# Eight experts for one panel without routing, placed between the routed groups, and expert weights loaded over 128 partitions

## The chip, the core and the metric

The kernel runs on one core of one Trainium2 chip. The metric is device time in microseconds (us) of one execution, from launch to end. A core has a matrix engine (PE, with its weight loads counted as PEld), a vector engine (DVE), an activation engine (ACT), a general engine (POOL) and a queue engine (SP) that issues transfers. ACT and POOL issue transfers too. Engines run their own instruction streams in order and meet through semaphores.

## What is computed

Two rounds of graph attention plus feed-forward over 4096 nodes of 128 features. The second feed-forward is a mixture of 8 experts, of which each node uses the best 2.

```python
x = x + L0_gnn(layernorm(x), adj)      # attention over a 4096x4096 adjacency
x = x + L0_ffn(layernorm(x))           # one 128x128 linear layer
x = x + L1_gnn(layernorm(x), adj)      # attention again
x = x + L1_ffn(layernorm(x))           # mixture of experts:

gate_logits = x_flat @ Wg + bg + bias
topk_vals, topk_idx = top_k(gate_logits, 2)
topk_w = softmax(topk_vals)
combine = (one_hot(topk_idx, 8) * topk_w[..., None]).sum(axis=1)
h = relu(einsum('td,edh->teh', x_flat, W1) + b1)      # hidden width 256
y = einsum('teh,ehd->ted', h, W2) + b2
out = einsum('ted,te->td', y, combine)
```

## The kernel before

**Tiling.** The 4096 nodes are 32 tiles of 128, and 8 panels of 4 tiles (512 nodes). `node_stage(layer)` does the linear parts, `attention_stage(layer)` the attention. In the attention stage an outer loop runs over the panels `w` whose rows are computed and an inner loop over the 8 panels `j` that they attend to. For each pair DVE and ACT make gates from a broadcast row `s1_row` (L241, L249), DVE cuts the adjacency mask with them (L1171, L1190) and PE multiplies 64 times 258 columns (L1283). Panel `w`'s sums are drained by ACT (`drain_sums`, L1328), added on POOL (`add`, L1480 to L1486) and finished on DVE (`finish`, L1104).

**Queues in the second attention.** The SP queue brings the row of each panel (`next_row`, L1055), one panel ahead. The bytes of masks already used (panels 1 and 2) become the expert weights. With row 4 SP waits for `row_zero`, which POOL gives after a memset in its iteration `w` = 3 (L1530), and then issues three loads: `W1_in` without its last row (L1060, 127 partitions), the bias row (L1061), and `W1_last`, the last row broadcast to 127 partitions (L1062). The row of panel 5 stands behind them on the same queue. In its iteration `w` = 4 POOL waits for these loads and subtracts `W1_last` from `W1_in` (L1536, four instructions, semaphore `W1_less`), and then computes the factors of the norm (`norm_factors`, L438 to L443), for which ACT's `norm_parts` (L461) waits at the end of the panel. `W2_in` is loaded with row 5 (L1067). ACT and POOL split the weights into high and low halves (`split_part`, `low_of_weights` L1524) at `w` = 5 and 6.

**Routing.** While panels go on, finished panels are normed, gated (`gate_panel`), ranked per expert (`count`, `ranks`, `place`) and scattered by POOL into a table `xs` in HBM, sorted by expert (`send`, L570, 8 indirect transfers per panel). Part 0 is panels 0 to 4, part 1 panels 5 to 7. A part's table has tiles of 128 rows: 48 in part 0 and 32 in part 1, 20 groups of 4 tiles.

**The expert stage** (`moe_stage`) starts when the last sums are there. For each group `g`: PE turns the rows (`turn_rows`, L1655, 8 transposes), ACT copies them out (`turned`, L1735), PE computes the hidden layer (`hidden`, L1676, 24 matmuls of 128 columns, weights found through registers), ACT and DVE make high and low halves of the result (`high` L1742, `low` L1786), PE goes down (`down`, L1692 and L1697, 28 matmuls, with the next group's register loads in `columns_of`), ACT copies the result (`results`, L1747) and POOL scatters it to its nodes in HBM (`give_back`, L1632, 4 indirect transfers). PE's order in iteration `g` is hidden(g), turn_rows(g+1), down(g-1). POOL's order is send(5), give_back(0), give_back(1), send(6), give_back(2), give_back(3), send(7), give_back(4) to give_back(19). `ranks` of panel 5 runs behind hidden(0). When a part's results have landed SP reads them back (`results(part)`, L1608, one transfer per panel) and DVE adds them with their weights (`combine`, L1823, 8 instructions per panel). ACT stores panels 0 to 4, SP panels 5 to 7 (L1592).

Of the kernel before, what the change touches and what calls it, by code (L numbers as in the profile page):

```python
# [77 lines left out]
TILE_BASE = (0, PART_TILES[0])  # L78
SLOT_TILES = sum(PART_TILES)
ROWS_KEPT = 3  # L80
SLOT_GROUPS = SLOT_TILES // SUB
GROUPS_FIRST = PART_TILES[0] // SUB

# [13 lines left out]
def gnn_moe_kernel(nc, x, adj, W0, a0, Wf, bf, W1, a1, Wg, bg, gbias, We1, be1, We2, be2, out):  # L97
# [6 lines left out]
    with ExitStack() as ctx:  # L104
# [899 lines left out]
        def attention_stage(layer):  # L1004
# [18 lines left out]
            if layer == 1:  # L1023
# [4 lines left out]
                experts_loaded = stage_sem(L + "experts_loaded")  # L1028
# [3 lines left out]
                row_zero = stage_sem(L + "row_zero")  # L1032
# [16 lines left out]
            def _(sp):  # L1049
                def next_row(w):  # L1050
# [5 lines left out]
                    if layer == 1 and w == 4:  # L1056

                        by_row = We1.rearrange("e d h -> d e h")
                        sp.wait_ge(row_zero, 1)
                        sp.dma_start(W1_in[0:LAST_F], by_row[0:LAST_F]).then_inc(experts_loaded, 16)  # L1060
                        sp.dma_start(W1_in[LAST_F:F], be1.rearrange("(o e) h -> o e h", o=1)).then_inc(experts_loaded, 16)  # L1061
                        sp.dma_start(W1_last[0:LAST_F], by_row[LAST_F:F].to_broadcast((LAST_F, E, HID)))\  # L1062
                            .then_inc(experts_loaded, 16)
                    if layer == 1 and w == 5:
                        sp.wait_ge(W1_less, SUB)
                        for h in range(2):
                            sp.dma_start(W2_in.rearrange("p (e b) f -> p e b f", e=E)[:, 4 * h:4 * h + 4],  # L1067
                                         We2.rearrange("e (b p) f -> p e b f", b=HB)[:, 4 * h:4 * h + 4])\
                                .then_inc(experts_loaded, 16)
# [295 lines left out]
            def split_part(act, w, q):  # L1365

                if w in (5, 6):
# [3 lines left out]
                    act.wait_ge(experts_loaded, 16 * (3, 5)[w - 5])  # L1371
                    if w == 5:
                        act.wait_ge(W1_less, SUB)
# [97 lines left out]
            def _(pool):  # L1471
# [40 lines left out]
                else:  # L1512
                    constants(pool)
                    for w in range(1, PANELS):
# [32 lines left out]
        def moe_stage(acc_out, weights_low, table_chain):  # L1547
# [32 lines left out]

            def part_of(g):
                return int(g >= GROUPS_FIRST)

# [3 lines left out]
            def store(eng, part):  # L1587
                xv = X[:].rearrange("p (c s) f -> p c (s f)", s=SUB)
                for c in PART_PANELS[part]:
# [76 lines left out]
            def tensor(pe):  # L1666
# [15 lines left out]
                def down(g, ahead):  # L1682
                    at_col = at_cols[g]
                    pe.wait_ge(h_low, HB * g + HB)
                    if g:
                        pe.wait_ge(y_in, g)
# [209 lines left out]
```

## Time and profile before

| | |
|---|---|
| median of 3 runs | 806.19 us (805.05 to 806.84) |
| the profiled execution | 806.34 us |
| its span, first to last instruction | 804.4 us |
| PE busy in the span | 619.9 us (77%) |
| DVE | 569.5 us (71%) |
| ACT | 460.6 us (57%) |
| POOL | 359.5 us (45%) |
| mean granted clock of PE | 0.905 |
| matrix products of the attention, L1283 | 460.7 us, 4048 instructions |
| indirect transfers issued by POOL, L570 and L1632 | 143.7 us, 144 instructions |

A busy share is a mean over stages with different limits, so the table only says where to look. The chain of work that ended last says which engine or transfer set the time in each stage, the waits say who stood idle for whom, and a busy time by stretches compares like stretches with each other.

### The profile page before, as it was taken

What the parts mean: (1) busy time and instruction counts of PE and PEld (TensorE: products, weight loads), DVE (VectorE), ACT (ScalarE), POOL (GpSimd) and SP (SyncE); (2) the same over time, 40 slices, a digit from 0 to 9 for tenths busy, and PEclk for the clock granted to TensorE, in tenths of its full rate; (3) what the DMA queues carried; (4) which work ended last, traced back from release to release, by engine and by line L of the source; (5) the groups of instructions that cost most, each with busy time, mean ns of one, the idle gap of its engine ahead of it and who ended that gap; (6) DMA issues with size and microseconds to landing.
All of it is one profiled execution on the core that took longest, in us unless ns stands there. A gap on an engine that the chain in (4) does not pass through costs nothing.

```text
span 804.4 us, 17246 instructions
## 1 busy us (share of the span) xinstructions
PE 619.9 (77%) x5815; PEld 530.8 (66%) x5815; DVE 569.5 (71%) x1395; ACT 460.6 (57%) x729; POOL 359.5 (45%) x470
## 2 busy tenths in 40 slices
PE   4537899999999979579999992007999989979700
PEld 3426788888888868468888882005887877767500
DVE  4869888989989768898787880014989976623613
ACT  3858977877877634767757650005778456545300
POOL 2324544535533213225125560016676527777771
PEclk9859999999999998799999997556999999989955
DMA  9956698899896000004000010002100144243534
GB/s 159 82 53 56 63 88 74 78 94 77 80 96 58 5 0 1 15 1 67 15 1 26 31 51 24 24 32 73 34 25 5 55 103 127 78 123 91 201 98 134
DMA packets 51060, 50.23 MB, mean 62 GB/s; under 512 B 7927, under 2 KB 43831, under 8 KB 50999
## 3 DMA queue, kind: packets, MB, share of 16 engines
q0 software_dynamic: 23040, 26.26, 28.1%
q1 hardware_dynamic: 27000, 21.87, 11.0%
q10 hardware_dynamic: 960, 1.31, 0.6%
q8 instruction: 35, 0.57, 0.3%
q14 instruction: 25, 0.20, 0.1%
HBM read 85.90 MB, written 13.85 MB: 124 GB/s over the span
## 4 chain that ended last, share of the span: by engine, by line
PE 19%; POOL 10%; DVE 8%; DMA 7%; issue 5%; SPq 5%; ACT 3%; POOLq 0%; DVEq 0%; ACTq 0%
PE PS L1283 13%; POOL ys L1632 8%; DMA mask<-in_L_ffn_W 6%; SPq L1061 5%; PE PS L1676 2%; PE PS L1697 2%; DVE work L241 1%; ACT work L249 1%; DVE work L1171 1%; DVE work L1137 1%; POOL xs L570 1%; ACT work L1328 1%; DVE work L1190 1%; DVE X L1823 1%; POOL mask L1536 1%
## 5 line engine op out<-in xcount | busy, mean ns | idle before, releaser
L1283 PE MATMUL PS<-V,work 128*128 128x258 f16 x4048 | 460.7, 275 | 93.3 <-DVE work L1190 60.7
L1283 PEld LDWEIGHTS PS<-V,work 128*128 128x128 fp8e4 x4048 | 394.5, 98 | 156.9 <-issue 101.0
L249 ACT ACTIVATE work<-s_row,s_big 128x512 uint8<-128x512 f32 (+1 forms) x254 | 201.6, 863 | 117.3 <-DMA s_row<-s_rows 59.7
L241 DVE TENSOR_SCALAR work<-s_row,neg_s 128x512 uint8<-128x512 f32 (+1 forms) x258 | 166.7, 648 | 55.8 <-DMA s_row<-s_rows 54.3
L1171 DVE TENSOR_TENSOR work<-mask,work 128x512 uint32<-128x512 uint32 x128 | 93.3, 729 | 54.2 <-PE PS L1283 29.9
L206 POOL DMA_DIRECT2D raw<-in_adj x128 | 70.5, 554 | 79.7 <-DVE turned L215 59.0
L1190 DVE TENSOR_TENSOR work<-mask,work 128x512 uint32<-128x512 uint32 x126 | 93.7, 743 | 0.1
L570 POOL DMA_INDIRECT xs<-mask x64 | 65.2, 1019 | 33.0 <-issue 17.4
L1480 POOL TENSOR_TENSOR work<-work 128x258 f32<-128x258 f32 x56 | 44.1, 795 | 66.5 <-ACT work L1328 66.2
L224 ACT ACTIVATE mask<-turned 128x2048 uint16 (+2 forms) x36 | 61.7, 1714 | 19.1 <-DVE turned L215 19.1
L1328 ACT ACTIVATE work<-PS,AC 128x258 f32<-128x258 f32 x128 | 51.8, 473 | 30.0 <-PE PS L1283 26.3
L1786 DVE SCALAR_TENSOR_TENSOR mask<-PS,mask 128x512 f16<-128x512 f32 x40 | 27.0, 688 | 41.7 <-ACT mask L1742 41.3
L1491 POOL TENSOR_TENSOR work<-work,V 128x516 f32<-128x516 f32 x16 | 22.2, 1393 | 62.9 <-ACT V L1362 62.9
L1676 PE MATMUL PS<-s_row,mask 128*128 128x128 f16 x480 | 44.7, 227 | 1.1 <-ACT s_row L1735 1.1
L1632 POOL DMA_INDIRECT ys<-work,mask x40 | 39.3, 984 | 12.2 <-issue 12.2
L1632 POOL DMA_INDIRECT ys<-mask x40 | 39.2, 981 | 12.2 <-issue 11.9
L1697 PE MATMUL PS<-mask 128*128 x480 | 44.3, 227 | 0.0
L215 DVE STREAM_TRANSPOSE turned<-raw 128x1024 uint32<-128x1024 uint32 x32 | 39.6, 1237 | 6.2 <-DMA raw<-in_adj 6.1
L1676 PEld LDWEIGHTS PS<-s_row,mask 128*128 x480 | 33.8, 98 | 10.9 <-issue 2.2
L1823 DVE SCALAR_TENSOR_TENSOR X<-V,mask,X 128x128 f32<-128x128 f32 x64 | 17.8, 347 | 31.3 <-DMA V<-ys 31.0
L1697 PEld LDWEIGHTS PS<-mask 128*128 128x128 f16 x480 | 33.6, 100 | 5.6 <-issue 0.3
L1536 POOL TENSOR_TENSOR mask<-mask 128x512 f32<-128x512 f32 x4 | 5.8, 1464 | 61.7 <-DMA mask<-in_L_ffn_W 61.7
(209 smaller groups left out, 619.4 us busy)
## 6 DMA issues: line engine op xcount, KB each, us to landing
raw<-in_adj POOLq DMA_DIRECT2D x128, 128.0 KB, 6.7
mask<-xs SPq DMA_DIRECT2D x80, 64.5 KB, 1.9
V<-ys SPq DMA_DIRECT2D x8, 512.0 KB, 4.6
s_row<-s_rows SPq DMA_DIRECT2D x14, 256.0 KB, 6.5
X<-in_x SPq DMA_DIRECT2D x8, 256.0 KB, 4.9
mask<-in_L_ffn_W SPq DMA_DIRECT2D x2, 1016.0 KB
out_x<-X ACTq DMA_DIRECT2D x20, 64.0 KB
xs<-raw SPq DMA_DIRECT2D x2, 516.0 KB
```

Of the source, the lines that this page charges most:

```text
L206: pool.dma_start(raw[32 * g:32 * g + 32, n % 2], adj_g[w, n, g], max_dma_last_dim=4096)\
L224: part = nc.scalar.mul(mask[:, w, panels.start:panels.stop, 4 * P * n:4 * P * n + 4 * P].bitcast(U16), turned[:].rearrange("p c i -> p (c ...
L241: last = nc.vector.tensor_scalar(gate8[j % 2][:, :, s], s1_row[:, w % 2, :], neg_s2[:, SUB * j + s:SUB * j + s + 1], float(ONE_BYTE), ALU. ...
L249: last = nc.scalar.activation(gate8[j % 2][:, :, s], s1_row[:, w % 2, :], ACT.Relu, scale=BIG, bias=s2_big[:, SUB * j + s:SUB * j + s + 1])
L570: nc.gpsimd.indirect_dma_start(out=xs[:, :], out_offset=bass.IndirectOffsetOnAxis(ap=slots[:, v, n:n + 1], axis=0), in_=xrow[:, v % ROWS_K ...
L1171: nc.vector.tensor_tensor(m1, adj_w, gate8[j % 2].rearrange("p i s -> p (i s)").bitcast(U32), ALU.bitwise_and).then_inc(m1_ready, 1)
L1190: nc.vector.tensor_tensor(m2, adj_w, m1, ALU.bitwise_xor).then_inc(masks_ready, 1)
L1283: last = nc.tensor.matmul(acc(ib, m), lhs[:, s, ib * P:ib * P + P], V[m][:, SUB * j + s, :], start=(j == 0 and s == 0), stop=(j == PANELS ...
L1328: last = nc.scalar.activation(scaled[ib % 2][:, m, :], acc(ib, m), ACT.Identity, scale=AC[:, m, bass.ds(w * SUB + ib, 1)])
L1632: nc.gpsimd.indirect_dma_start(out=ys[:, :], out_offset=bass.IndirectOffsetOnAxis(ap=row_to[:, SUB * g + s:SUB * g + s + 1], axis=0), in_= ...
L1676: last = nc.tensor.matmul(PS[:, bank, s * P:s * P + P], W1_p[:, w_part, bass.ds(at_col[s] + b * P, P)], xT[g % 2][:, x_part, s * P:s * P + P],
L1697: last = nc.tensor.matmul(PS[:, 5, s * F:s * F + F], hid[g % 2][:, h_part, b, s * P:s * P + P], W2_p[:, w_part, bass.ds(at_col[s] + b * P, ...
```

## The change

1. Panel 7 is no longer routed. Part 1 is panels 5 and 6. Panel 7's 512 nodes go through all 8 experts; the outputs are weighted by `comb`, which is zero for experts not chosen.
2. The work of the expert stage is a list of units, `UNITS`: groups 0 to 17, and one unit for each expert of panel 7 (negative numbers). A unit of panel 7 has no transposes, 6 hidden matmuls of 512 columns with fixed addresses, 28 down matmuls with fixed addresses, and 4 DVE instructions that add its output from PSUM to X (`combine_all`) in place of ACT's copy and POOL's scatter. From unit 8 on, the outputs alternate between two PSUM banks.
3. A part's table has one tile less: 47 and 23 tiles. Groups 11 and 17 have 3 tiles.
4. `W1_in` is loaded over 128 partitions, `W1_last` is broadcast to 128, both as soon as panel 2's masks are used; the memset and `row_zero` go. The bias row is loaded after the subtraction.
5. `ranks` of panel 5 comes ahead of hidden(0). The table of part 1 is made after `place` of panel 6, at group 4 in place of 7. `send` of panel 6 stands ahead of give_back(3). Panels 0 to 4 are combined at units 21 to 25, and ACT stores panels 0 to 4 and 7.

```diff
-PART_PANELS = (range(FIRST), range(FIRST, PANELS))
+PART_PANELS = (range(FIRST), range(FIRST, PANELS - 1))
-PART_TILES = tuple(2 * len(r) * SUB + E for r in PART_PANELS)
+PART_TILES = tuple(2 * len(r) * SUB + E - 1 for r in PART_PANELS)
+A_BACK = (21, 22, 23, 24, 25)
+UNITS = (0, 1, 2, 3, 4, 5, 6, 7, -1, 8, -2, 9, -3, 10, -4, 11, 12, 13, -5, 14, 15, -6, 16, 17, -7, -8)
...
                         by_row = We1.rearrange("e d h -> d e h")
-                        sp.wait_ge(row_zero, 1)
-                        sp.dma_start(W1_in[0:LAST_F], by_row[0:LAST_F]).then_inc(experts_loaded, 16)
-                        sp.dma_start(W1_in[LAST_F:F], be1.rearrange("(o e) h -> o e h", o=1)).then_inc(experts_loaded, 16)
-                        sp.dma_start(W1_last[0:LAST_F], by_row[LAST_F:F].to_broadcast((LAST_F, E, HID)))\
-                            .then_inc(experts_loaded, 16)
+                        sp.wait_ge(masks_ready, PANELS * 3)
+                        sp.dma_start(W1_in, by_row).then_inc(W1_loaded, 16)
+                        sp.dma_start(W1_last, by_row[LAST_F:F].to_broadcast((P, E, HID))).then_inc(W1_loaded, 16)
                     if layer == 1 and w == 5:
                         sp.wait_ge(W1_less, SUB)
+                        sp.dma_start(W1_in[LAST_F:F], be1.rearrange("(o e) h -> o e h", o=1)).then_inc(W1_loaded, 16)
...
-                        if w == 3:
-                            pool.wait_ge(masks_ready, PANELS * 3)
-                            pool.wait_ge(summed_ready, w)
-                            nc.gpsimd.memset(W1_last[96:P], 0.0).then_inc(row_zero, 1)
-                            pool.wait_ge(row_zero, 1)
                         if w == 4:
-                            pool.wait_ge(experts_loaded, 16 * 3)
+                            pool.wait_ge(W1_loaded, 16 * 2)
...
             def gpsimd(pool):
                 send(pool, FIRST)
                 for g in range(SLOT_GROUPS):
-                    if g in (2, 4):
-                        send(pool, FIRST + g // 2)
+                    if g == 3:
+                        send(pool, FIRST + 1)
                     give_back(g)
...
+                        if g < 0:
+                            col = (-1 - g) * HID + b * P
                             for n, (x_part, w_part) in enumerate(PARTS):
+                                last = nc.tensor.matmul(PS[:, bank, :], W1_p[:, w_part, col:col + P],
+                                                        xTf[:, x_part].rearrange("p s q -> p (s q)"),
                                                         start=(n == 0), stop=(n == len(PARTS) - 1))
...
+                pe.wait_ge(acc_out, 4 * PANELS + 3)
+                ranks(pe, FIRST, lambda a, b: PS[:, 5, a:b])
+                for u, g in enumerate(UNITS):
+                    hidden(u)
+                    if 0 <= g < SLOT_GROUPS - 1:
                         turn_rows(pe, g + 1)
+                    if u == 0:
                         columns_of(1)
                     else:
+                        down(u - 1, UNITS[u + 1] if u + 1 < len(UNITS) else -1)
...
+            def combine_all(u):
+                e = -1 - UNITS[u]
+                dve.wait_ge(y_done, u + 1)
+                if e:
+                    dve.wait_ge(yd_in, e)
+                for s in range(SUB):
+                    t = TILES - SUB + s
+                    last = nc.vector.scalar_tensor_tensor(X[:, t, :], PS[:, y_bank(u), s * F:s * F + F],
+                                                          comb[:, s, e:e + 1], X[:, t, :], ALU.mult, ALU.add)
+                last.then_inc(yd_in, 1)
...
+                    if u and UNITS[u - 1] < 0:
+                        combine_all(u - 1)
                     if g in batches:
                         destinations(*batches[g])
-                for c in range(2, PANELS):
+                    if u in A_BACK:
+                        combine(A_BACK.index(u))
+                combine_all(len(UNITS) - 1)
+                for c in PART_PANELS[1]:
                     combine(c)
```

## Rows read from the trace of the kernel before

**Rows 1.** The page's chain that ended last, shares of the span by line.
```profile
PE PS L1283 13%; POOL ys L1632 8%; DMA mask<-in_L_ffn_W 6%; SPq L1061 5%; PE PS L1676 2%; PE PS L1697 2%; DVE work L241 1%; ACT work L249 1%; DVE work L1171 1%; DVE work L1137 1%; POOL xs L570 1%; ACT work L1328 1%; DVE work L1190 1%; DVE X L1823 1%; POOL mask L1536 1%
```

**Rows 2.** Panels 3, 4, 5 by stretch: us, engine busy (count), PE clock, DMA share, GB/s.
```profile
436.18:466.37 30.19, 29.43 (x287) 25.59 (x284) 24.75 (x67) 18.82 (x34) 18.78 (x23) 1.00 0.10 32
466.37:560.11 93.74, 33.80 (x287) 27.99 (x284) 26.18 (x67) 19.12 (x34) 23.91 (x27) 0.67 0.13 41
560.11:591.65 31.54, 29.72 (x289) 25.60 (x287) 28.55 (x67) 23.19 (x41) 19.56 (x25) 1.00 0.08 26
```

**Rows 3.** Waits, 432 to 560 us: us in total, times, longest.
```profile
POOL mask L1536 <- DMA mask<-in_L_ffn_W: 61.7, 1, 61.7
...
PE PS L1283 <- DVE work L1190: 54.5, 1, 54.5
```

**Rows 4.** Timeline of SP's queue around the weight loads: start us, us, instruction.
```profile
423.45 0.34 SPq L1055 DMA_DIRECT2D s_row<-s_rows  x1
...
449.50 0.27 SPq L1060 DMA_DIRECT2D mask<-in_L_ffn_W  x1
449.82 40.52 SPq L1061 DMA_DIRECT2D mask<-in_L_ffn_b  x1
490.38 0.25 SPq L1062 DMA_DIRECT2D mask<-in_L_ffn_W  x1
```

**Rows 5.** Busy time by stretch: inside the stall, and while W2 loads.
```profile
500.00:532.00 32.00, 0.00 (x0) 0.00 (x0) 0.00 (x0) 0.00 (x0) 0.00 (x0) 0.50 0.07 24
...
545.40:551.50 6.10, 3.95 (x22) 2.69 (x20) 1.91 (x4) 3.53 (x7) 3.30 (x7) 0.75 0.76 215
```

**Rows 6.** Timeline: POOL's subtraction, and a DVE gate beside POOL's weight halves.
```profile
539.58 5.75 POOL L1536 TENSOR_TENSOR mask<-mask 128x512 f32<-128x512 f32 x4 [61.75 <-DMA mask<-in_L_ffn_W]
...
568.99 2.94 DVE L241 TENSOR_SCALAR work<-s_row,neg_s 128x512 uint8<-128x512 f32 x1
```

**Rows 7.** Timeline of PE in the expert stage: groups 0, 8, 12, 14 and 15.
```profile
651.12 2.32 PE L1676 MATMUL PS<-s_row,mask 128*128 128x128 f16 x24 [0.42 <-ACT s_row L1735]
...
691.54 2.31 PE L1676 MATMUL PS<-s_row,mask 128*128 128x128 f16 x24
...
713.71 1.03 PE L1655 MATMUL PS<-raw,mask 128*128 128x128 f16 x8 [4.79 <-DMA mask<-xs]
...
726.98 2.17 PE L1676 MATMUL PS<-s_row,mask 128*128 128x128 f16 x24
729.02 0.61 PE L1655 MATMUL PS<-raw,mask 128*128 128x128 f16 x8
729.46 0.22 PE L1692 MATMUL PS<-raw,mask 128*128 128x128 f16 x1
...
731.99 2.27 PE L1676 MATMUL PS<-s_row,mask 128*128 128x128 f16 x24
```

**Rows 8.** Timeline of PE in the attention: matmuls of 258 columns without a gap.
```profile
439.82 22.07 PE L1283 MATMUL PS<-V,work 128*128 128x258 f16 x199
```

**Rows 9.** Timeline of POOL: first and last of 104 indirect transfers of the expert stage.
```profile
656.17 1.02 POOL L570 DMA_INDIRECT xs<-mask  x1 [14.08 <-DVE mask L562]
...
788.45 0.97 POOL L1632 DMA_INDIRECT ys<-work,mask  x1 [0.30 <-issue]
```

**Rows 10.** Timeline: the last drains, DVE's place of panel 5.
```profile
650.76 1.58 ACT L1328 ACTIVATE work<-PS,AC 128x258 f32<-128x258 f32 x4
...
655.11 0.19 DVE L551 TENSOR_TENSOR mask<-mask,raw 128x32 f32<-128x32 f32 x1 [3.67 <-ACT mask L545]
```

**Rows 11.** Costs of one: ACT's high, DVE's low, DVE's sum from PSUM (ns min/median/max).
```profile
L1742 ACT ACTIVATE mask<-PS 128x512 f16<-128x512 f32 x40 | 23.6, 596 | 16.6 <-PE PS L1676 16.1 <-issue 0.5
...
L1786 DVE SCALAR_TENSOR_TENSOR mask<-PS,mask 128x512 f16<-128x512 f32 x40 | 27.0, 688 | 41.7 <-ACT mask L1742 41.3
...
L921 DVE SCALAR_TENSOR_TENSOR X<-PS,rstd,X x64: 333/343/352, 21.5 to 321.6; 128x128 f32<-128x128 f32 x64
```

**Rows 12.** Timeline of DVE: the last combines, panels 5 to 7.
```profile
794.14 6.77 DVE L1823 SCALAR_TENSOR_TENSOR X<-V,mask,X 128x128 f32<-128x128 f32 x24 [27.19 <-DMA V<-ys]
```

More of the change, by code:

```diff
@@ L1679, in hidden @@
                                                         start=(n == 0), stop=(n == len(PARTS) - 1))
-                        last.then_inc(h_done, 1)
[L1682 to L1686, printed above, removed]
-                    for s in range(SUB):
-                        if s == 2 and ahead < SLOT_GROUPS:
+                        else:
+                            for s in range(tiles_of(g)):
+                                for n, (x_part, w_part) in enumerate(PARTS):
+                                    last = nc.tensor.matmul(PS[:, bank, s * P:s * P + P],
+                                                            W1_p[:, w_part, bass.ds(at_cols[g][s] + b * P, P)],
+                                                            xT[g % 2][:, x_part, s * P:s * P + P],
+                                                            start=(n == 0), stop=(n == len(PARTS) - 1))
@@ L1689, in down @@
+                        last.then_inc(h_done, 1)
+                def down(u, ahead):
+                    g = UNITS[u]
+                    bank = y_bank(u)
+                    pe.wait_ge(h_low, HB * u + HB)
+                    if u:
+                        wait_y_read(pe, u)
+                    else:
+                        pe.wait_ge(ranks_in, FIRST + 1)
+                    for s in range(tiles_of(g) if g >= 0 else SUB):
+                        if s == 2 and ahead >= 0:
                             if ahead == GROUPS_FIRST:
@@ L1745, in results, with high @@
-                def results(g):
-                    act.wait_ge(y_done, g + 1)
-                    nc.scalar.copy(flat(y_rows(g)), PS[:, 5, :]).then_inc(y_in, 1)
-                def exp_of(n):
-                    act.wait_ge(w_arg, n + 1)
-                    cols = slice(SUB * PART_PANELS[n].start, SUB * PART_PANELS[n].stop)
+                def high(u, b):
+                    act.wait_ge(h_done, HB * u + b + 1)
+                    if b == 0 and u >= 2:
+                        act.wait_ge(y_done, u - 1)
+                    nc.scalar.activation(hid[u % 2][:, 0, b, :], PS[:, 1 + 2 * (u % 2) + b, :], ACT.Relu)\
+                        .then_inc(h_high, 1)
@@ L1752, in exp_of, with results @@
+                def results(u):
+                    if UNITS[u] >= 0:
+                        act.wait_ge(y_done, u + 1)
+                        nc.scalar.copy(flat(y_rows(UNITS[u])), PS[:, y_bank(u), :]).then_inc(y_in, 1)
+                def exp_of(part):
+                    act.wait_ge(w_arg, 2 - part)
+                    cols = share_of(part)
                     nc.scalar.activation(wts[:, 1, cols], wts[:, 0, cols], ACT.Exp).then_inc(w_exp, 1)
-                for g in range(SLOT_GROUPS):
+                ranks_out(act, FIRST, PS[:, 5, 0:(SUB + 1) * E])
```

200 lines of the change are left out of this document (113 added, 87 removed).

## Prediction

> **What bounds the kernel now.** I read the chain of work that ended last first, because it says which stage has which limit. After the matrix products of the attention (13%) it names three things that should not be there: POOL's scatters to `ys` (8%), the weight transfers (6%), and SP's issue of the bias row (5%) [rows 1]. So there are two places to look at.
>
> The first is the weight load. The busy time by panel shows it: panel 3 takes 30.19 us and panel 5 takes 31.54, but panel 4 takes 93.74 with the same number of instructions on PE [rows 2]. The waits name the chain: POOL waits 61.7 us for the weights, PE 54.5 us for masks [rows 3]. SP's queue says why. Row 4 goes out at 423.45; the load of `W1_in` at 449.50; the bias row's issue then occupies SP for 40.52 us, and only at 490.38 does `W1_last` go out, with row 5 behind it [rows 4]. POOL gets its weights at 539.58 [rows 6], 49.2 us later. Inside the stall the transfer engines are busy to 0.07 and move 24 GB/s; while `W2_in` loads, over 128 partitions, it is 0.76 and 215 GB/s [rows 5]. 0.07 is about one of 16 engines.
>
> The second is the expert stage. POOL issues 104 indirect transfers from 656.17 to 788.45 [rows 9], (788.45 - 656.17) / 103 = 1.284 us each, almost without a pause. PE needs 5.01 us for a group (731.99 - 726.98) [rows 7], 4 scatters of POOL take 5.14, and POOL has 24 sends besides. So POOL is the bound and PE runs ahead of it.
>
> **Weights over 128 partitions.** SP may now issue both loads once panel 2's masks are cut, so between row 4 (423.45) and 436.18, when panel 3 is past its first masks [rows 2, 4]. Two loads of 1.05 MB at 215 GB/s take 10 us (an estimate from [rows 5]). POOL is free for the subtraction at 539.58 - 61.75 = 477.83 [rows 6], so at least 41 us cover it; the cover is gone under 50 GB/s. Row 5 goes out behind 10 us of loads, not 90, long before its gates. The memset goes too; it was beside other work. The bias row now waits for the subtraction on SP, with `W2_in` and row 6 behind it, and nobody needs any of these before panel 5's middle.
>
> What is late next is POOL: 5.75 us of subtraction now lie between its sends and `norm_factors`, under the last masks of panel 4. ACT's `norm_parts`, and behind it the gate of panel 5, wait for that, some 2 to 3 us; PE has the masks of one `j` in hand. Panel 5 already has four POOL operations of this kind and takes 31.54, so I take 31.5 for panel 4. Gain 93.74 - 31.5 = **62.2 us**, bounds 93.74 - 30.19 = 63.6 and, if all 5.75 us reach PE, 57.8.
>
> A row speaks for a price here: a DVE gate beside POOL's weight halves took 2.94 us [rows 6]. The Trainium skill's page "SBUF — State Buffer", section "Who interferes with whom", says that DVE and GpSimd share a port pair which is an exclusive lock, held for the whole instruction, while the other fully blocks. By that rule DVE would lose the whole subtraction and the gain would be 57.8. The trace agrees on the single instruction; panel 5, where it happens too, is only 1.35 us longer than panel 3, so I keep 62.2.
>
> **The expert stage.** I lay it out on the clock of before, as if it began where it does now; all of it then moves by the 62.2 us.
>
> *PE.* `ranks` of panel 5 now comes ahead of hidden(0) and waits for the third drain: two of four instructions from 650.76, so 651.55 [rows 10], and about 0.4 us for the ranks. hidden(0) starts at 651.95 in place of 651.12, and what stood at 691.54 (iteration 8) stands at 692.4 [rows 7].
> From a plain group: hidden 2.04 us (726.98 to 729.02), transposes 0.44, down with its register loads 2.53 (729.46 to 731.99) [rows 7]. A unit of panel 7 does not occur in the trace. Its six hidden matmuls of 512 columns cost by column 22.07 / 199 x 512 / 258 = 0.220 us each [rows 8], 1.32 together. Its 28 down matmuls have fixed addresses, as the transposes have: 0.44 / 8 = 0.055 each, 1.54. So 2.86 us; the upper bound is a whole group's 5.01. A group with its unit takes 7.87.
> Iterations 8 to 15 are four such pairs: 692.4 + 31.5 = 723.9. From there, with hidden(u) + transposes + down(u - 1) and 1.9 for the three tiles of group 11: iteration 16 ends at 728.3, 17 at 733.3, 18 at 737.2, 19 at 741.2, 20 at 746.2 (group 14 done), 21 at 750.1, 22 at 754.1, 23 at 758.7 (group 16 done). Group 17 is done 1.32 + 1.9 later, at 761.9. The stall of 4.79 us in front of group 12 [rows 7] goes: part 1 now ends with panel 6, whose send ends with POOL's 28th instruction (653.6 + 28 x 1.284 = 689.6, below) and not, as panel 7's, with its 40th (656.17 + 40 x 1.284 = 707.5).
>
> *Does PE wait within this?* Between the end of a group's hidden and its down lie 0.44 + 1.54 + 1.32 = 3.3 us; high and low need 0.60 + 0.69 [rows 11] and their latencies. Each unit adds 4 sums from PSUM on DVE, 1.4 us [rows 11], in the time in which PE goes on to the next hidden. From unit 21 on DVE also has a `combine` of 6.77 / 3 = 2.26 us per unit [rows 12]. From its first low of unit 21, at about 747.6, it then has 10 lows, 5 combines and 3 times 4 sums, 6.9 + 11.3 + 4.1 = 22.3 us, so it is done at about 770, before it is wanted again at 772.7 (below). I take no stall.
>
> *POOL.* DVE's place of panel 5 waits for ACT's copy of the ranks and begins at 655.11 now [rows 10]; with ranks ahead of hidden(0) this is some 2.6 us earlier, so the first send starts at 653.6. POOL has 16 sends and 70 scatters, 86 instead of 104. Alone it would start the last at 653.6 + 85 x 1.284 = 762.7. But it meets PE: 71 instructions bring it to 744.8, and group 14 is there only at 746.2 + 0.6 (ACT's copy). Then 746.8, 751.9, 757.1; group 16 is copied at 759.3, so POOL goes on to 764.4, and the last of group 17's three starts at 767.0. That is 788.45 - 767.0 = 21.5 us earlier, the bound by POOL alone 25.8.
>
> *End.* From the last scatter to the first combine of part 1 it is 794.14 - 788.45 = 5.69 us as before; then 16 combines in place of 24, 4.51 instead of 6.77 [rows 9, 12]; from there 3.5 us of stores to the end of the span (804.4). Panel 7's own sums end about 770 and its store goes out from ACT beside this. 767.0 + 5.69 + 4.51 + 3.5 = 780.7: **23.7 us** gained.
>
> **Sum.** The span of the profiled execution falls from 804.4 to 804.4 - 62.2 - 23.7 = 718.5; with the 1.9 us around the span (806.34 - 804.4) 720.4, and 0.15 less on the scale of the median (806.19). I say **720**.
>
> **Rivals.**
> *Units cost what a group costs.* The added units might be held by register-free issue that is no faster than the rest, or by the way from hidden through ACT and DVE, since a unit is short. For it: 7 units stand ahead of the end of group 17, and DVE is at its fullest there. Against it: the transposes run at 0.055. Price 7 x (5.01 - 2.86) = 15 us, time 735. PE would then be the bound of the whole stage and POOL would pause between scatters.
> *The loads stay slow.* If 128 partitions still go to one engine, the loads take 40.5 + 49.2 = 89.7 us from between 423.45 and 436.18, so the weights come between 513 and 526 in place of 539.58: gain 14 to 26 in place of 62.2, time 756 to 768. Against it: `W2_in` has 128 partitions and moved at 215 GB/s. This would be the case in which the change does not do what it says. The Trainium skill's page "DMA: Bandwidth & Descriptors", section "Why a DMA increments its semaphore by 16 and not by 1", says that the number of engines is the largest divisor up to 16 of the outermost dimensions, 1 for 127 partitions; by that rule this rival falls, and the rate inside the stall agrees.
> *Slower than before.* The broadcast of one row to 128 partitions reads the same 8 KB over and over; with 127 it was the slower of the two, 49.2 against 40.5. It stands ahead of row 5. If it got worse, the panel would wait longer than now. With 23.7 us gained later, the point is weights that come after 539.58 + 23.7 = 563.3, which is 127 us or more for the two loads, under 17 GB/s; at 150 us it would be 829. Only a load slower than the one-engine rate does that.
> *POOL alone bounds.* If units are cheaper than I have them, the last scatter starts at 762.7 and the time is 716; this is the forecast's own lower end.
>
> **Chances.** The forecast with its own bounds (714 to 728): 0.76. Units at a group's price, 728 to 738: 0.15. Slow loads, 750 to 770: 0.05. Slower than before: 0.02. Anything else: 0.02. The range takes in the forecast and the first rival: low is 716 less the 1.4 us by which panel 4 could be shorter, high is 735 and a little: 714 to 737. A measurement of this kernel tells about 0.2% from no change, 1.6 us; faster 0.97, same 0.01, slower 0.02.
>
> **What would show it.** Panel 4's stretch at 30 to 33 us, with no PE idle for DVE's masks and the clock at 1.00; both weight loads done within about 20 us of row 4; the bias row's issue short. In the expert stage 86 indirect transfers, the first some 2.5 us nearer to the last drain; a pair of group and unit at 7.9 us on PE; no wait for part 1's rows; POOL pausing only from group 14 on, by 2 us each at groups 14 and 16. I am wrong if panel 4 keeps more than 36 us, if a pair takes 9 us or more, or if the last combine waits for DVE's own work and not for the read back.

## The result and the profile after

The changed kernel takes **719.79 us** (median of 4 runs, 718.43 to 720.62); the kernel before, run beside it, takes 806.52 us (805.05 to 807.22, 4 runs). The ratio is **0.8925, with a 95% interval of 0.8906 to 0.8944**. The span of the profiled execution is 717.6 us in place of 804.4. The forecast was 720.

The first view is the chain of work that ended last, first by engine and then by line.

```profile
PE 35%; DVE 8%; issue 4%; ACT 4%; POOL 1%; DMA 1%; POOLq 0%; DVEq 0%; ACTq 0%
PE PS L1286 21%; PE PS L1737 5%; PE PS L1711 5%; DVE work L245 2%; DVE work L1174 1%; ACT work L253 1%; DVE work L1140 1%; ACT work L1331 1%; DVE work L1193 1%; PE PS L1705 1%; POOL ys L1653 1%; PE PS L1680 1%; PE PS L1731 1%; PE PS L1313 1
```

Of the three entries that should not have been in the chain of before [rows 1], the weight transfers and SP's issue are gone. POOL's scatters went from 8% to 1%, and the expert stage's matmuls (L1737, L1711) stand in their place. It would be easy to read from this that PE bounds the expert stage now; further down this turns out to be wrong.

The panels show where the attention got shorter (same columns as [rows 2], panels 3, 4 and 5 of after).

```profile
436.15:466.34 30.19, 29.44 (x287) 25.59 (x284) 24.05 (x67) 18.93 (x34) 16.84 (x22) 1.00 0.10 29
466.34:501.33 34.99, 31.07 (x287) 26.27 (x284) 28.52 (x67) 19.00 (x34) 22.38 (x26) 0.95 0.18 54
501.33:532.35 31.02, 29.76 (x287) 25.48 (x284) 28.17 (x67) 23.24 (x42) 21.56 (x26) 1.00 0.08 27
```

Panel 4 fell from 93.74 to 34.99 us, 58.75 less. It did not fall to the 31.5 of the forecast, and its mean clock is 0.95. SP's timeline answers [rows 4]: both weight loads are issued one right behind the other, 3.1 us behind row 4 and within 1.0 us (426.49 to 427.51), row 5 follows 30.2 us behind row 4, one panel later, and the bias row occupies SP for 0.25 us in place of 40.52.

```profile
423.42 0.34 SPq L1059 DMA_DIRECT2D s_row<-s_rows  x1
426.49 0.39 SPq L1064 DMA_DIRECT2D mask<-in_L_ffn_W  x1
426.93 0.58 SPq L1065 DMA_DIRECT2D mask<-in_L_ffn_W  x1
453.61 0.36 SPq L1059 DMA_DIRECT2D s_row<-s_rows  x1
482.81 0.25 SPq L1068 DMA_DIRECT2D mask<-in_L_ffn_b  x1
```

What is left in panel 4 above its neighbours stands in the timelines of three engines (start us, us, instruction, idle before it and its releaser; cut together here in order of time).

```profile
469.77 11.73 PE L1286 MATMUL PS<-V,work 128*128 128x258 f16 x105
...
477.84 4.94 POOL L1535 TENSOR_TENSOR mask<-mask 128x512 f32<-128x512 f32 x4
...
478.00 4.81 DVE L429 TENSOR_SCALAR mask<-mask 128x4 f32<-128x4 f32 x1
...
484.66 12.20 PE L1286 MATMUL PS<-V,work 128*128 128x258 f16 x96 [3.17 <-DVE work L1193]
484.97 0.28 POOL L442 TENSOR_SCALAR mask<-mask 128x4 f32<-128x4 f32 x1 [2.20 <-DVE mask L437]
```

POOL no longer waits for weights: its four subtractions start at 477.84, as the forecast had it (477.83). But VectorE's instruction of line 429, on 128 x 4 numbers, lasts 4.81 us; where nothing stands beside it the same one takes 0.17. It ends when POOL's run of four ends (477.84 + 4.94 = 482.78; 478.00 + 4.81 = 482.81). The masks behind it are late, and PE idles for 3.17 us. The first of the norm factors (L442) starts at 484.97, when this pause of PE is over.

In the expert stage the rows that answer [rows 9, 12] are these (POOL, DVE).

```profile
594.33 1.02 POOL L574 DMA_INDIRECT xs<-mask  x1 [11.38 <-DVE mask L566]
...
691.60 0.97 POOL L1653 DMA_INDIRECT ys<-work,mask  x1 [0.30 <-ACT work L1789]
...
703.49 0.97 POOL L1653 DMA_INDIRECT ys<-work,mask  x1 [0.30 <-issue]
...
701.72 1.11 DVE L1883 SCALAR_TENSOR_TENSOR X<-PS,mask,X 128x128 f32<-128x128 f32 x4
709.66 4.54 DVE L1893 SCALAR_TENSOR_TENSOR X<-V,mask,X 128x128 f32<-128x128 f32 x16 [6.83 <-DMA V<-ys]
```

POOL issues 86 indirect transfers, (703.49 - 594.33) / 85 = 1.284 us each, the pitch of before, and no gap in between is longer than the 0.30 us or 0.31 that always stands there. The chain joins POOL at the scatter of 691.60 because ACT's copy happened to land last in front of it, yet the gap there is 0.30 like the others: a releaser named with an idle time no longer than the usual one is no wait. So from the first send on POOL works without a break, and PE is not the bound.

**The account.** PE's first row transposes of the stage start at 590.01 instead of 649.21, so the attention gave 59.2 us. From there to the last scatter it is 113.5 us instead of 139.2, which is 25.8 less, and from the last scatter to the end of the span 14.1 instead of 15.9, 1.8 less. Together 86.8, the difference of the spans. The 25.8 are POOL's two savings: 18 transfers fewer at 1.284 us are 23.1, and its first transfer comes 2.6 us nearer to the transposes (4.32 us behind them instead of 6.96).

### The profile page after: what moved, and what is told of

It reads as the page before. It is cut to its first block, busy times and chain, and to the rows that moved or that the text cites. A ratio compares the mean times of both kernels' runs of the same rounds, so it can differ in the third digit from the quotient of the medians.

```text
span 717.6 us, 17380 instructions
## 1 busy us (share of the span) xinstructions
PE 619.5 (86%) x5932; PEld 531.2 (74%) x5932; DVE 582.1 (81%) x1415; ACT 464.8 (65%) x736; POOL 340.8 (47%) x451
## 4 chain that ended last, share of the span: by engine, by line
PE 35%; DVE 8%; issue 4%; ACT 4%; POOL 1%; DMA 1%; POOLq 0%; DVEq 0%; ACTq 0%
PE PS L1286 21%; PE PS L1737 5%; PE PS L1711 5%; DVE work L245 2%; DVE work L1174 1%; ACT work L253 1%; DVE work L1140 1%; ACT work L1331 1%; DVE work L1193 1%; PE PS L1705 1%; POOL ys L1653 1%; PE PS L1680 1%; PE PS L1731 1%; PE PS L1313 1%; DVE X L1893 1%
## 5 line engine op out<-in xcount | busy, mean ns | idle before, releaser
L245 DVE TENSOR_SCALAR work<-s_row,neg_s 128x512 uint8<-128x512 f32 (+1 forms) x258 | 163.8, 637 | 1.5 <-ACT s_row L900 1.5
L574 POOL DMA_INDIRECT xs<-mask x56 | 58.0, 1036 | 27.9 <-issue 15.2
L1830 DVE SCALAR_TENSOR_TENSOR mask<-PS,mask 128x512 f16<-128x512 f32 x52 | 34.9, 689 | 27.1 <-ACT mask L1783 26.4
L1737 PE MATMUL PS<-mask 128*128 (+1 forms) x612 | 48.3, 220 | 0.1
L1783 ACT ACTIVATE mask<-PS 128x512 f16<-128x512 f32 x52 | 30.8, 597 | 20.2 <-PE PS L1711 15.4
L1737 PEld LDWEIGHTS PS<-mask 128*128 128x128 f16 x612 | 39.9, 97 | 4.5 <-issue 0.4
L1653 POOL DMA_INDIRECT ys<-mask x36 | 35.0, 971 | 11.0 <-issue 10.4
L1711 PE MATMUL PS<-s_row,mask 128*128 128x128 f16 x420 | 38.0, 224 | 0.9 <-ACT s_row L1776 0.8
L1653 POOL DMA_INDIRECT ys<-work,mask x34 | 33.6, 990 | 10.4 <-issue 9.4
L1711 PEld LDWEIGHTS PS<-s_row,mask 128*128 x420 | 28.7, 97 | 8.5 <-issue 1.5
L1365 ACT ACTIVATE V<-work 128x516 f16<-128x516 f32 x32 | 20.0, 641 | 21.5 <-DVE work L1140 21.5
```

The costliest lines, as they stand in the source:

```text
L245: last = nc.vector.tensor_scalar(gate8[j % 2][:, :, s], s1_row[:, w % 2, :], neg_s2[:, SUB * j + s:SUB * j + s + 1], float(ONE_BYTE), ALU. ...
L574: nc.gpsimd.indirect_dma_start(out=xs[:, :], out_offset=bass.IndirectOffsetOnAxis(ap=slots[:, v, n:n + 1], axis=0), in_=xrow[:, v % ROWS_K ...
L1653: nc.gpsimd.indirect_dma_start(out=ys[:, :], out_offset=bass.IndirectOffsetOnAxis(ap=row_to[:, SUB * g + s:SUB * g + s + 1], axis=0), in_= ...
L1711: last = nc.tensor.matmul(PS[:, bank, s * P:s * P + P], W1_p[:, w_part, bass.ds(at_cols[g][s] + b * P, P)], xT[g % 2][:, x_part, s * P:s * ...
L1737: last = nc.tensor.matmul(PS[:, bank, s * F:s * F + F], hid[u % 2][:, h_part, b, s * P:s * P + P], W2_p[:, w_part, cols], start=False, sto ...
```

## The experiments

### Each part alone

`weights_only` is the kernel before with the weight loads of the change; `units_only` is the changed kernel with the weight loads of before.

```
 # weights_only, on the kernel before
-    sp.wait_ge(row_zero, 1)
-    sp.dma_start(W1_in[0:LAST_F], by_row[0:LAST_F])...
+    sp.wait_ge(masks_ready, PANELS * 3)
+    sp.dma_start(W1_in, by_row)...
...
 # units_only, on the kernel after
-    sp.wait_ge(masks_ready, PANELS * 3)
-    sp.dma_start(W1_in, by_row)...
+    sp.wait_ge(row_zero, 1)
+    sp.dma_start(W1_in[0:LAST_F], by_row[0:LAST_F])...
```

> The kernel before with part 4 of the change alone: both weight loads over 128 partitions as soon as panel 2's masks are cut, no memset, the bias row after the subtraction; routing and expert stage as before. If the two gains are independent and the weight load is worth what the changed kernel's trace shows for panel 4 (34.99 us in place of 93.74), the time is 806.5 - 58.8 = 747.7 us. If the prediction's own figure for this part holds (62.2), it is 744.3. If the gain needs the new expert stage, it is above 750.

> The changed kernel with the weight loads of before (127 partitions, after POOL's memset, bias row between them). Independent gains: the stall of panel 4 is back, 719.8 + 58.8 = 778.6 us, that is 27.9 less than before. The prediction's figure for the expert stage alone was 23.7, which would be 782.8.

Measured: `weights_only` 746.97 us (745.82 to 748.02; ratio 0.9253, 0.9235 to 0.9272), `units_only` 778.83 us (777.22 to 779.12; ratio 0.965, 0.9634 to 0.9666), beside 807.22 for the kernel before. Both lie within 0.8 us of what was expected from the changed kernel's trace. So the weights give 60.2 and the rest of the change, parts 1, 2, 3 and 5, 28.4; the sum, 88.6, is 1.9 more than the 86.7 of both together, and 0.7 of that is the time of the kernel before, which was 807.22 beside these two and 806.52 beside the changed kernel. In `weights_only` panel 4 takes 33.50 us, 1.5 less than in the changed kernel, with the same pause of PE:

```profile
486.18 10.73 PE L1282 MATMUL PS<-V,work 128*128 128x258 f16 x96 [3.15 <-DVE work L1189]
```

The same 96 matmuls take 10.73 us here and 12.20 in the changed kernel: they ran at a lower clock there (more under the last heading). These 1.5 us (of one execution each) and the 0.7 cover the difference, so nothing here shows the two parts to depend on each other otherwise, and the expert stage's 28 us is above the 23.7 of the forecast whatever the loads do.

### Which part of the weight change does it

`both127` issues both loads early, but over 127 partitions as before; `in127` does so with the first load alone.

```
-    sp.dma_start(W1_in, by_row)...
+    sp.dma_start(W1_in[0:LAST_F], by_row[0:LAST_F])...
...
-    sp.dma_start(W1_last, by_row[LAST_F:F].to_broadcast((P, E, HID)))...      # both127 only
+    sp.dma_start(W1_last[0:LAST_F], by_row[LAST_F:F].to_broadcast((LAST_F, E, HID)))...
```

> The changed kernel with both weight loads over 127 partitions again, but issued as early as in the changed kernel and without the bias row between them. If the partition count is the cause (one transfer engine, 40.5 + 49.2 us as in the kernel before), the weights are there at about 426.5 + 90 = 516, row 5 behind them, POOL's subtraction is 23 us earlier than before, panel 4 takes about 70 us and the time is about 755. If the late issue or the bias row between the loads was the cause, the time is that of the changed kernel, 719.8.

> The changed kernel with W1_in alone over 127 partitions, W1_last over 128. One engine needs 41 us for it, from 426.5 to about 468, and POOL wants it at 477.8; row 5 is wanted at about 483. If a slow load costs only when somebody waits for it, the time is 719.8 within 1.5 us and only the load's own time shows. If a load on one engine holds up what is queued behind it on SP beyond that (row 5 issued at 453.6 now), panel 4 grows by what row 5 is late.

Measured: `both127` 755.58 us (754.69 to 756.48, 2 runs; ratio 0.9365, 0.933 to 0.9399), `in127` 718.17 us (717.12 to 719.22, 2 runs; ratio 0.8901, 0.8867 to 0.8935). SP's queue in `both127`, then POOL's subtraction:

```profile
425.95 0.27 SPq L1064 DMA_DIRECT2D mask<-in_L_ffn_W  x1
426.27 40.62 SPq L1065 DMA_DIRECT2D mask<-in_L_ffn_W  x1
467.00 44.15 SPq L1059 DMA_DIRECT2D s_row<-s_rows  x1
...
517.05 5.75 POOL L1536 TENSOR_TENSOR mask<-mask 128x512 f32<-128x512 f32 x4 [39.78 <-DMA mask<-in_L_ffn_W]
```

The issue of each transfer is held for about as long as the narrow load ahead of it takes, some 40 us for a megabyte, as in [rows 4]. Panel 4 takes 71.64 us. So issuing both loads early, with the memset gone and the bias row out of their way, gives 93.74 - 71.64 = 22.1 us over 127 partitions, and the 128th partition the other 36.7 (71.64 - 34.99) of the changed kernel's 58.75. How the 22.1 divide among the early issue, the memset and the bias row was not tried. In `in127` the first load is as slow (SP's next issue takes 40.85 us), but the second moves over 128 partitions and POOL starts the subtraction at 477.74 without waiting: one narrow load is through before POOL wants it, two are not. The time of `in127` is not told apart from the changed kernel's. The Trainium skill's page "DMA: Bandwidth & Descriptors", section "Why a DMA increments its semaphore by 16 and not by 1", gives the number of engines as the largest number up to 16 that divides the outermost dimension of both sides, one for 127 partitions. These runs agree: some 40 us for one load here, while in the changed kernel both, issued from 426.5 on, are through by 440, behind which the transfers fall from 155 to 46 GB/s.

### What holds panel 4 above 31.5

Theory: while POOL runs its subtractions on SBUF, VectorE is held, and where VectorE has no slack PE waits for masks. Rival: the subtractions cost because `norm_factors`, and the routing behind them, come 4.9 us late. Three kernels move the same four subtractions. `spread` puts one behind every second of the eight sends ahead of them; `swap` puts them behind the norm factors; `moved` puts them into panel 3's pass, one behind the sends, one behind the norm factors, two behind `low_parts` (POOL's low halves of the panel's normed rows, L475).

```
-    if w == 4:                                  # behind send(pool, w - 3)
-        pool.wait_ge(W1_loaded, 16 * 2)
-        for q in range(SUB):
-            less(q)                             # one subtraction of 128 x 512
 # spread:  send(pool, w - 3, less if w == 4 else None), less(n // 2) after every odd n
 # swap:    norm_factors(pool, w - 1), then the four
 # moved:   w == 3:  send, less(0), norm_factors, less(1), low_parts, less(2), less(3)
```

> The changed kernel with POOL's four subtractions put one by one between the indirect transfers of the same iteration (after every second one) in place of one behind the other after them. They end at the same time, so norm_factors is as late as in the changed kernel. Theory 1, the lock: a subtraction holds DVE for as long as POOL runs without a break, 4.94 us now, about 1.25 us each then; panel 4 falls from 34.99 to 31 to 33 us and the time by 2 to 4 us, to 716 to 718. Theory 2, the late norm_factors and behind it ACT's gates make panel 4 long: nothing moves, 719.8.

> The four subtractions of W1_low stand behind the norm factors of panel 3 in POOL's order instead of ahead of them; nothing else moves. Lock theory: wherever the four stand in a row (4.9 us), VectorE is held for about as long, and PE waits for masks: some VectorE instruction of 0.2 to 0.7 us shows about 4.9 us, panel 4 takes 32 to 33.5 us, the time is 717.5 to 720. Rival, late norm factors: the subtractions cost only because the norm factors, and with them the routing of panel 3, came 4.9 us late; then panel 4 falls to 30.2 to 30.7 us as in the version with the subtractions in panel 3, and the time to 714.5 to 716.

> The changed kernel with the four subtractions moved to POOL's iteration before (panel 3), into its pauses there: one after the indirect transfers, one after norm_factors, two after low_parts. The loads have landed by then if they run at 200 GB/s (426.5 + 11 us). By theory 1 (the lock) single pieces where DVE has slack cost it little: panel 4 at 30.2 to 31.5, panel 3 at most 1.5 us longer, time 715 to 717. By theory 2 (norm_factors late) it gains the same 4 us here, since norm_factors is no longer late. If neither is the cause but the weight traffic itself, panel 4 stays near 35.

Measured: `spread` 718.91 us (715.57 to 719.57; ratio 0.8908, 0.8894 to 0.8923), `swap` 719.73 us (717.91 to 720.99; ratio 0.8911, 0.8891 to 0.893) and `moved` **714.27 us** (713.2 to 715.16; ratio 0.885, 0.8833 to 0.8868). By their times `spread` and `swap` are not told apart from the changed kernel; `moved` is faster. Panel 4 takes 33.00, 33.13 and 30.20 us in the profiled executions (that of `spread` was its fastest, 715.57 us). The timeline of `spread`, POOL and DVE:

```profile
472.90 1.28 POOL L1529 TENSOR_TENSOR mask<-mask 128x512 f32<-128x512 f32 x1
...
472.15 3.04 DVE L1109 SCALAR_TENSOR_TENSOR X<-work,rden,X 128x128 f32<-128x128 f32 x4
...
476.71 1.55 DVE L245 TENSOR_SCALAR work<-s_row,neg_s 128x512 uint8<-128x512 f32 x1
480.18 1.82 DVE L245 TENSOR_SCALAR work<-s_row,neg_s 128x512 uint8<-128x512 f32 x1
```

The VectorE instruction beside each of the last three subtractions is longer than its like: a gate (L245) takes 0.51 alone and 1.55 and 1.82 here, the four of L1109 3.04 instead of 1.14. These three cost VectorE 1.0 to 1.9 us each, and PE idles for 2.10 us behind them. `spread` does not decide between the theories, since its norm factors are late too (483.14). `swap` has them early (POOL, DVE, PE):

```profile
480.24 0.28 POOL L442 TENSOR_SCALAR mask<-mask 128x4 f32<-128x4 f32 x1 [2.57 <-DVE mask L437]
482.21 6.30 POOL L1539 TENSOR_TENSOR mask<-mask 128x512 f32<-128x512 f32 x4
...
482.51 1.77 DVE L1193 TENSOR_TENSOR work<-mask,work 128x512 uint32<-128x512 uint32 x1
484.20 1.52 DVE L245 TENSOR_SCALAR work<-s_row,neg_s 128x512 uint8<-128x512 f32 x1
485.76 1.62 DVE L1174 TENSOR_TENSOR work<-mask,work 128x512 uint32<-128x512 uint32 x1
...
490.58 5.28 PE L1286 MATMUL PS<-V,work 128*128 128x258 f16 x32 [2.17 <-DVE work L1193]
...
511.74 4.05 DVE L245 TENSOR_SCALAR work<-s_row,neg_s 128x512 uint8<-128x512 f32 x1
516.63 12.40 PE L1286 MATMUL PS<-V,work 128*128 128x258 f16 x96 [2.13 <-DVE work L1193]
```

The norm factors run at 480.24, 4.7 us earlier than in the changed kernel, and still PE loses 2.17 us: the masks and gates beside POOL's four take 1.5 to 1.8 us in place of 0.5 to 0.7, one beside each. The single instruction of 4.9 us that was expected did not appear; the hold was divided among these. The 33.13 alone would not decide: the 32 matmuls behind the pause take 5.28 us, with a granted clock of 0.66 from 490 to 495, where `spread` has 3.68 at 1.00, so 1.6 of it are the clock's. At 1.00 the panel would take about 31.5, an estimate from these numbers that lies between the two theories' ranges. What decides is the order of events. In `swap` PE idles although the norm factors are early. In the changed kernel they start only after PE's pause (484.97 against 484.66), and VectorE waits for nobody between 474.59 and 487.55, so the pause comes from VectorE's own lateness. The rival falls as the cause of the pause; why it is 1.0 us shorter in `swap` was not tried. Panel 5 of `swap` loses 2.13 us in the same way, under a run of POOL's three weight halves (3.38 us from 512.09), and takes 34.16 us, 1.5 of it by a lower clock behind that pause; the changed kernel had a pause of 0.51 there. `moved` has the same four subtractions in panel 3's pass, and neither panel pays (panels 3 and 4):

```profile
435.19:465.18 29.99, 29.32 (x287) 25.62 (x284) 26.11 (x64) 18.94 (x34) 22.69 (x26) 1.00 0.23 65
465.18:495.38 30.20, 29.45 (x288) 25.60 (x286) 25.72 (x72) 18.97 (x34) 17.22 (x22) 1.00 0.08 28
```

VectorE is held there too: the instruction of line 429 takes 1.14 us, and beside the last two subtractions a mask takes 1.12 and a gate 1.53 (0.69 and 0.51 alone). But the second subtraction falls into a wait of VectorE for PE (1.27 us), another such wait follows (0.53), and PE never waits for a mask. So the price is not the subtraction's time, it is what of it exceeds VectorE's slack where it falls. `moved` is 5.5 us faster than the changed kernel, nearly all of it panel 4 (34.99 - 30.20 = 4.8), and beats both kernels.

### What bounds the expert stage

`plus8` sends the tiles of groups 0 and 1 a second time, into another table; `minus8` does not send them, clears their rows with one more transfer in the attention stage, and so leaves their results out of the sum; `units_last` puts all eight units behind group 17.

```
 # plus8 / minus8, in POOL's loop over the groups
     give_back(g)
+    if g == 1:                       # plus8
+        for k in range(2):
+            give_back(k, ys_more)
...
+    if g >= 2:                       # minus8
         give_back(g)
 # units_last
+UNITS = tuple(range(18)) + tuple(range(-1, -9, -1))
```

> POOL sends the eight tiles of groups 0 and 1 a second time, into another table, right behind the first time: eight more indirect DMAs of 1.28 us, 10.3 us of POOL's time. If POOL alone bounds the expert stage in the changed kernel: last scatter 10.3 us later relative to the last first matmul of the attention, and the time 719.8 + 10.3 = 730.1 (729 to 731). If PE's groups 14 to 17 bound it, as the forecast had it, the slack that POOL would have there takes part of it: pauses of POOL before groups 14 and 16 shrink, and the time is 724 to 727. If the DMA queue behind POOL were the limit rather than POOL's own issue, the extra tiles would cost less than 1.28 us each on POOL's row, or more than that in the tail.

> The changed kernel without the 8 scatters of groups 0 and 1 (their rows of ys are cleared in the attention stage, so the results of these rows are left out of the sum; nothing else is). Theory A, POOL alone bounds the expert stage, as the changed kernel's trace reads: POOL comes 10.2 us earlier to group 16, whose output is there about 4 us before POOL now gets to it, so POOL gains 4 us and then waits: 715.6 us, with a pause of some 6 us before group 16. Theory B, the prediction's, PE bounds it from group 14 on: nothing or under 1 us is gained.

> The changed kernel with all 8 units of panel 7 behind group 17 in place of between the groups. PE then has 18 groups in a row at about 5.0 us and no static matmuls between them under which the register loads hide; POOL needs 5.1 us per group, so its last scatter stays at 703.5 within 1 us. PE ends its last unit at about 709 in place of 695, the last sums of panel 7 on DVE come at 711 and stand in front of the combines of part 1, which now begin at 709.7: 1 to 3 us more, 721 to 723. If the order of units mattered for POOL (theory B), POOL would come out earlier, since the groups then come first, and the time would be 715 to 719.

Measured: `plus8` 729.45 us (728.88 to 732.54; ratio 0.9046, 0.9022 to 0.907), 9.7 us more than the changed kernel. POOL's last scatter comes 125.2 us behind PE's first transposes (588.02) instead of 113.5, 11.7 more, and POOL's waits hold, behind the first send, nothing but issue. Its timeline with PE's, then its waits (total, times, longest):

```profile
588.02 0.61 PE L1684 MATMUL PS<-raw,mask 128*128 128x128 f16 x8
...
713.25 0.97 POOL L1654 DMA_INDIRECT ys<-work,mask  x1 [0.30 <-issue]
```

```profile
POOL ys L1654 <- issue: 21.3, 70, 0.3
POOL xs L575 <- DVE mask L567: 11.4, 1, 11.4
POOL xs L575 <- issue: 4.6, 15, 0.3
POOL ys_more L1654 <- issue: 2.4, 8, 0.3
```

Eight transfers added at group 1 come through in full at the end, where pauses in front of groups 14 and 16 would have taken part of them: POOL alone bounds the stage. They are 10.3 of the 11.7 us; the rest lies in single transfers of up to 1.70 us in place of 0.97. The attention of this execution was 2.0 us shorter, which is why the time grew less than the row.

`minus8`: 718.5 us (716.35 to 720.66; ratio 0.8914, 0.8885 to 0.8943), which its interval does not tell from the changed kernel. The 10 us went into a wait that the changed kernel does not show (POOL's first scatter):

```profile
611.05 0.97 POOL L1656 DMA_INDIRECT ys<-mask  x1 [9.43 <-DVE mask L1851]
```

POOL now stands 9.43 us for the destinations that DVE works out at line 1851, and then runs through to 700.15, 139.5 us behind the last panel's first matmul (560.67), against 140.1 in the changed kernel. Theory B's figure came (0.6 us gained on this chain), but not its reason: no pause appeared at groups 14 or 16, and the gain was swallowed early, by the next thing in line. So POOL's pitch is the bound, but with little behind it: shortening POOL's list at its front buys nothing until the destinations come sooner.

`units_last`: 724.73 us (724.11 to 726.59; ratio 0.8988, 0.896 to 0.9016), 4.9 us slower than the changed kernel and 1.7 above the range expected. Two readings come from it. First, what a group costs without a unit beside it, here and in the changed kernel (PE's timeline from one group's hidden to the next):

```profile
641.65 2.25 PE L1711 MATMUL PS<-s_row,mask 128*128 128x128 f16 x24
...
645.64 0.22 PE L1731 MATMUL PS<-raw,mask 128*128 128x128 f16 x1 [0.57 <-issue]
...
646.95 0.23 PE L1711 MATMUL PS<-s_row,mask 128*128 128x128 f16 x1
```

```profile
643.11 1.81 PE L1711 MATMUL PS<-s_row,mask 128*128 128x128 f16 x24
...
645.22 0.22 PE L1731 MATMUL PS<-raw,mask 128*128 128x128 f16 x1
...
646.78 1.46 PE L1705 MATMUL PS<-turned,mask 128*128 128x512 f16 x6
648.08 0.22 PE L1731 MATMUL PS<-raw,mask 128*128 128x128 f16 x1
...
649.64 0.28 PE L1711 MATMUL PS<-s_row,mask 128*128 128x128 f16 x2
```

The first fence is `units_last`: from group to group 5.30 us, with a pause for issue inside the down matmuls, ahead of the third tile, where the code loads the next group's addresses. The second is the changed kernel: group and unit together 6.53 us, no pause, and the 24 hidden matmuls take 1.81 instead of 2.25. By PE's order, down stands one iteration behind hidden. So the unit is 1.30 + 1.56 = 2.86 (its hidden from 646.78 to 648.08, and the down of the unit before it from 645.22 to 646.78), and the down from 648.08 to 649.64 is the group's own, with its register loads: 1.56 us, where the forecast had 2.53. Beside a unit the group costs 3.67. Second, the end. POOL's last scatter is at 701.80, 1.7 us earlier than the changed kernel's (1.2 of that from an earlier first transfer, 593.16), but DVE is still at work: its sums for the units, its lows and its combines stand in one queue (its timeline).

```profile
712.57 1.12 DVE L1883 SCALAR_TENSOR_TENSOR X<-PS,mask,X 128x128 f32<-128x128 f32 x4
713.84 4.54 DVE L1893 SCALAR_TENSOR_TENSOR X<-V,mask,X 128x128 f32<-128x128 f32 x16
```

The last combine starts at 713.84 right behind the last sums and waits for no transfer, where in the changed kernel DVE was through at 702.8 and waited 6.83 us for the read back. So the places between the groups do two things: they keep the units' work on DVE off the end, and they make the groups cheaper on PE.

## Why the prediction came out right, and where it was not

The total is right to 0.2 us, but two of its terms are wrong and cancel: the attention gave 3.0 less than forecast, the expert stage 3.9 more. That they cancel is luck.

**Weights: the mechanism right, 62.2 mis-sized.** The loads' engine share, the cover until 477.83, row 5 and the bias row came as told. The step that failed is "I keep 62.2": panel 5's 31.54 was taken as the price of panel 4's subtraction. The changed kernel gave 58.75, `weights_only` 60.2. None of the three signs named for panel 4 came: it took 34.99 us and not 30 to 33, PE idled 3.17 us for masks, and the clock was 0.95. Against the 30.20 of `moved`, 3.3 us are VectorE held by POOL (33.50 in the kernels whose clock stayed at 1.00) and 1.5 are the clock, a term that the forecast did not have. The working named the right row, the gate of 2.94 us [rows 6], and then set it aside. The 57.8 that it gave as a bound, with every microsecond of POOL's run reaching PE, was too low: the run took 4.94 us and not 5.75, and VectorE's slack pays a part, all of it in `moved`. "What is late next is POOL", the cause that the forecast gave for its 1.3 us, falls with the rival of late norm factors.

The Trainium skill's page "SBUF — State Buffer", section "Who interferes with whom", which the working drew on, says of the port pair that VectorE and POOL share that whoever issues first has it for the whole instruction, and the other fully blocks. The trace agrees where VectorE meets one subtraction at a time (a gate of 0.51 takes 1.55 and 1.82 us in `spread`), but the instruction of line 429 was held through four of them.

**Units: right in size.** 1.32 + 1.54 was forecast, 1.30 + 1.56 measured. "Units cost what a group costs" falls.

**PE from group 14 on: wrong.** The step that failed is "a group with its unit takes 7.87": it added the unit to the price of a group that stands alone. The three pairs from 636.13 to 656.08 take 6.65 each in the changed kernel, and a lone group in `units_last` still takes 4.91 on average (seven from 636.65 to 671.02). So the group is about 1.1 us cheaper beside a unit; the granted clock is 1.00 in both stretches. That the addresses, which a group's matmuls read from registers and a unit's do not, are fetched under the unit's matmuls fits these rows, but it is argued and was not tried by itself. With that, PE is no longer behind: ACT copied group 16 at 690.92, and POOL came to it at 695.52. The result is the rival "POOL alone bounds", which gave 762.7 on the clock of before for the last scatter; measured it is 703.49 + 59.2 = 762.7, against 767.0 in the forecast. This term, 4.3 us, and the read back below make up the 3.9. POOL's earlier start was forecast at 2.6 us and is 2.6: 656.17 - 649.21 = 6.96 from the first transposes became 594.33 - 590.01 = 4.32.

**End.** Forecast 5.69 + 4.51 + 3.5 = 13.7; measured 6.17 + 4.54 + 3.4 = 14.1. Only the read back is longer, by 0.5.

**Slower than before, loads still slow.** Neither came. `both127` is the case of the second: with the old width and the new place the kernel is at 755.6, just under that rival's range of 756 to 768.

## What to carry to other kernels

A right total is no proof of its terms: check each against its own row, since here one error of 3 us hid another of 4. The same four subtractions of POOL cost panel 4 3.3 us as a run where VectorE had no wait to spare, and nothing where it had some (`moved`), so such work is placed by the other engine's slack. The price of an instruction group read from a stage where it stands alone does not hold where other work stands beside it; when a second engine is close, work out the end for both as the bound.

## What the runs showed of the hardware that was not expected

**One small VectorE instruction can wait out a whole run of POOL's.** The instruction of line 429 was held through all four subtractions (4.81 us under 4.94), while in `swap` VectorE's larger ones took turns with the same four, one beside each, and POOL's run grew to 6.30 us. Size does not decide it: a gate of 128 x 512, also in `swap`, took 4.05 us under a run of three (3.38 us). What decides between the two was not tried.

**The clock after a pause.** PE idled 3.17 us in the changed kernel and 3.15 in `weights_only` and in `units_last`. Behind it the granted clock from 485 to 490 was 0.73 in the changed kernel and 1.00, the level of 2.4 GHz, in the other two. Cut finer, the changed kernel's was 0.50, the level of 1.2 GHz, from 484.66 to 487.5, and 1.00 again from 488.5 on.

```profile
485.00:490.00 5.00, 5.00 (x36) 3.91 (x34) 2.56 (x8) 3.79 (x8) 2.27 (x6) 0.73 0.83 237
```

```profile
485.00:490.00 5.00, 4.98 (x46) 4.42 (x47) 4.01 (x13) 3.83 (x8) 2.30 (x6) 1.00 0.87 231
```

The first row is the changed kernel, the second `units_last`; the columns are those of the panels above. It costs 1.5 us of panel 4 (34.99 against 33.50). The length of the pause alone does not decide it: the clock fell behind pauses of 3.17 us (changed kernel), 3.15 (`in127`, 0.67), 2.17 and 2.13 (`swap`), and stayed at 1.00 behind 3.15 and 3.16 (`weights_only`, `units_last`, `minus8`, `plus8`) and 2.10 (`spread`). Each of these is one execution, so it is not shown either that the program decides; the cause stays open.
